# Routing of a pair of batches moved ahead of the next pair's products, in an adaLN block with attention and a mixture of experts

## The chip, the cores and the metric

The kernel runs on one core of a Trainium2 chip. The metric is the device time of one execution in microseconds, from the first to the last instruction and the little that lies around them. PE is the matrix engine, PEld its weight load, DVE the vector engine, ACT the scalar engine, POOL GpSimd, SP the engine that mostly issues DMAs.

## What is computed

Sixteen batches of 256 tokens with 128 features pass one adaLN block. Half of it is attention with its own small MLP, half is a mixture of 32 experts of which each token picks 4:

```python
h = layernorm(x) * (1 + ca) + sa
x = x + ga * attn(h)                 # 16 heads of 8, relative bias, causal; then relu(z@W1)@W2 + y
h = layernorm(x) * (1 + cb) + sb
scores = sigmoid(h @ gate_w.T)                       # [4096, 32]
_, topk_ids = top_k(scores + e_bias, 4)
topk_w = scores[topk_ids] / sum                      # 4 weights a token
a = silu(h @ w1[e]) * (h @ w3[e]) * topk_w           # for the 4 experts e only
x = x + gb * sum_e(a @ w2[e])
```

## The kernel before

Everything is one hand-ordered program: each engine has its own instruction list, engines run their lists in order, and semaphores tie them together. It has four stages.

**Attention** runs first, one batch after the other.

**The turns** follow. Batches go in eight pairs. Turn k has up to three sets of work: `ms` is pair k, whose MLP product is made and added to `X`; `rs` is pair k-1, which is routed; `nxt` is pair k+1, whose first product (`hidden`) is made ahead. Turn 0 has no `rs`, turn 8 only `rs`. Turns 3 to 6 run in a hardware loop, the others are written out. I call the two batches of `ms` m0 and m1, those of `rs` r0 and r1, those of `nxt` n0 and n1. The steps are:

- `hidden` (PE, L1001): eight matmuls of the MLP's first product. ACT makes `relu` of it (L746). `mlp_out` (PE, L1010): sixteen matmuls of the second product. DVE's `mlp_out` (L1437 to L1448) scales it, adds it to `X` and takes statistics.
- `group_stats` (DVE, ends at L1462) makes mean and root for the four token tiles of the pair. ACT's `normal` (L754) then writes the normalised rows to `H2`, DVE's `modulated` (L1470, L1472) scales and shifts them.
- `logits` (PE, L1017 and L1021): transposes `H2`, and after ACT's copy multiplies it by the gate. ACT's `routed` makes the tanh (L762) and the four copies of each row that will be scattered (L764).
- `pick` (DVE, L1483 to L1513): scores, the top 4 experts of each token, their one-hots `OH` (L1499, bf16, 128 x 2 x 4 x 32), the 4 weights.
- `ranks` (PE, L1028): with triangular and all-ones matrices, the place of each token among those of its expert, added up in PSUM bank 6 over the batches. Since `OH` has one matrix for each of the 4 choices, each product is four matmuls; a batch takes 24.
- `place` (DVE, L1523 to L1529): reads the ranks from bank 6 and writes `posi`, the row in the DRAM table `xs` to which each of the 4 copies goes.
- POOL scatters a batch with 8 indirect DMAs (L613) once `posi` is there. `xs` has a region for each expert.

ACT's order in a turn is: relu of m0; routed r1; stage and evacuate m1's transposes (`m_evac`, L742); stage n0; relu of m1; normal m0; normal m1; m_evac of n0; routed m0.

**The experts** come next. Once all 16 batches are ranked, DVE works out from the counts which 128 rows each of 160 tiles takes. Each region is filled up with 128 padding rows behind its last real row, so that a tile that is not full holds rows whose output index is beyond the end and is not written. SP writes 17 and ACT writes 16 of these 72 KB blocks (`pad_zeros`, L327) after the counts are known. Then 40 steps of 4 tiles: SP loads rows from `xs`, PE, ACT and DVE make the expert's product, POOL scatters the output rows to `ys` (L630).

**The sum** over the 4 choices and the output end the kernel.

Of the kernel before, what the change touches and what calls it, by code (L numbers as in the profile page):

```python
# [25 lines left out]
P = 128  # L26
# [15 lines left out]
DW = 144  # L42
# [26 lines left out]
def build(nc, x, ln1_w, Wq, Wk, Wv, rel_bias, scale, Wo, ln2_w, W1, W2, gate_w, w1, w3, w2, e_bias, c, wmod,  # L69
          onehot, out):  # L70
    ctx = ExitStack()
    with ctx:
# [109 lines left out]
        OH = [sb(f"OH{i}", [P, TPB, TOPK, NE], BF16) for i in range(2)]  # L182
        OHT = sb("OHT", [P, TPB, TOPK, NE])
# [21 lines left out]
        rowi = sb("rowi", [1, NE], I32)  # L205
        zeros = L[0][:, 0:DW]
# [13 lines left out]
        def summed_on_pe(b):  # L220
# [102 lines left out]
        def pad_zeros(eng, engine, half):  # L323

            for e in range(half * NE // 2, (half + 1) * NE // 2, 8):
                for row in load_many(engine, rowi, e, DUMMY - P):
                    eng.dma_start(xs[bass.ds(row, P), :], zeros).then_inc(s["zero_done"], 16)  # L327

# [15 lines left out]
        def _(sp):  # L344
# [51 lines left out]

            sp.wait_ge(s["h_ready"], NB)
# [50 lines left out]
        def _(pool):  # L448
# [192 lines left out]
        def _(act):  # L641
# [185 lines left out]
        def _(pe):  # L827
# [197 lines left out]
            def count(at, left, right, start=False):  # L1025

                for k in range(TOPK):
                    last = pe.matmul(bank(6, NE, at * NE), left[:, :], right[:, k, :], start=start and k == 0, stop=True,  # L1028
                                     skip_group_check=True)
                return last  # L1030

            def all_before(n):

                count(0, rest, OH[n % 2][:, 0, :, :])
                return count(0, onesb, OH[n % 2][:, 1, :, :])

            def ranks(b, n):

                pe.wait_ge(s["r_mask"], b + 1)
                if not at(b, 0):  # L1040
                    all_before(n + 1)
                    count(1, rest, OH[(n + 1) % 2][:, 1, :, :])
                count(0, tri, OH[n % 2][:, 0, :, :], start=at(b, 0))
                count(1, onesb, OH[n % 2][:, 0, :, :])
                count(1, tri, OH[n % 2][:, 1, :, :]).then_inc(s["r_rank"], 1)

            def turn(ms, rs, nxt, k):
# [12 lines left out]
                if rs:  # L1060
                    ranks(*rs[1])
# [110 lines left out]
        def _(dve):  # L1172
# [302 lines left out]
            ids = nt1[:, 0:TPB * TOPK]  # L1475
            oht = OHT[:, :, :, :].rearrange("p t k e -> p (t k) e")

            def pick(b, j):

                step = Steps(dve, "rt_s")  # L1480
# [12 lines left out]
                for t in range(TPB):  # L1493
# [8 lines left out]
                                  ).then_inc(s["r_mask"], 1)  # L1502
                dve.wait_ge(s["r_mask"], b + 1)
# [12 lines left out]
                assert step.n == STEPS_R - 2, step.n  # L1516

            def place(b, j):

                step = Steps(dve, "rt_s", start=STEPS_R - 2)  # L1520
                step.at = b * STEPS_R
# [9 lines left out]
                assert step.n == STEPS_R, step.n  # L1531
# [25 lines left out]
            dve.scalar_tensor_tensor(rowi[:, :], iota_e[0:1, :], float(REGION), cnt[0:1, :], ALU.mult, ALU.add  # L1557
                                     ).then_inc(s["rows_ready"], 1)
# [16 lines left out]
            st(dve.tensor_scalar(nt1[:, 0:2], tv[:, 0:2], NE - 0.5, float(P), ALU.is_lt, ALU.mult))  # L1575
            st.wait()
            st(dve.tensor_tensor(nt2[:, 0:2], tile_no[:, :], tv[:, 2:4], ALU.subtract))
            st.wait()
            st(dve.tensor_tensor(nt2[:, 0:2], nt2[:, 0:2], nt1[:, 0:2], ALU.mult))
            st.wait()  # L1580
            st(dve.scalar_tensor_tensor(tv[:, 2:4], tv[:, 0:2], float(REGION), nt2[:, 0:2], ALU.mult, ALU.add))
# [3 lines left out]
            dve.tensor_copy(treg[:, :, :].rearrange("p a b -> p (a b)"), PS[0:1, 1, :]).then_inc(s["t_ready"], 1)  # L1585

# [15 lines left out]
            def y_evac(i, par, buf, turns=None):  # L1602
# [6 lines left out]
                dve.tensor_copy(yidx[par][:, :], tag[buf][:, :, 1]).then_inc(s["y_ev"], 1)  # L1609
# [70 lines left out]
```

## Time and profile before

| | |
|---|---|
| median of 3 runs | 772.16 us (770.06 to 773.45) |
| the profiled execution's own time | 773.28 us |
| its span | 771.5 us |
| busy: PE, PEld, DVE, ACT, POOL | 507.6, 403.4, 439.4, 277.4, 422.6 us |
| mean granted clock of PE | 0.826 of full speed |
| turns (with the first `hidden`) | about 266 to 489 us of the span |
| scatter to `xs` ends, first rows of the experts arrive | 511, 516 us |
| last scatter to `ys` | 738 us |

No engine is busy all the time. The stages follow each other, and in each another engine or a chain through several engines sets the time, so the shares of busy time alone say little about what one change is worth. The profiled execution is 1.1 us above the median of the runs.

### The profile page before, as it was taken

The numbers are of one execution on the slowest core, as the hardware profiler recorded it, in microseconds if no ns is written. First come the engines' busy times: TensorE is split into PE (matmuls) and PEld (weight loads), VectorE is DVE, ScalarE is ACT, GpSimd is POOL, SyncE is SP. The second block draws the span as 40 slices with busy tenths as digits, with TensorE's granted clock in tenths as the row PEclk, the third lists the DMA queues.
The fourth block names the chain that finished last, engine by engine and source line by source line (L and its number), as shares of the span: only waits on it lengthen the run. The fifth ranks groups of instructions, "written<-read, shape, count | busy, mean of one in ns | idle before, by whom it ended". The sixth has DMA issues, their size and how long they took to land.

```text
span 771.5 us, 15393 instructions
## 1 busy us (share of the span) xinstructions
PE 507.6 (66%) x4420; PEld 403.4 (52%) x4421; DVE 439.4 (57%) x1272; ACT 277.4 (36%) x579; POOL 422.6 (55%) x633
## 2 busy tenths in 40 slices
PE   2578888888887655745745663118777888776247
PEld 0245555555555444634644552118677777676236
DVE  5877888888787545665566566504334333333117
ACT  0257777787786422322331332002221212111000
POOL 5565666656651002555554655633777777777720
PEclk9869999999999987676766766559998889879659
DMA  7970000000320500111111111533433333332068
GB/s 220 302 176 3 0 1 0 0 0 0 116 106 3 157 11 20 43 43 51 36 46 42 46 46 40 155 106 101 121 99 94 103 107 108 104 89 66 8 231 313
DMA packets 65758, 63.90 MB, mean 83 GB/s; under 512 B 9853, under 2 KB 57200, under 8 KB 65712
## 3 DMA queue, kind: packets, MB, share of 16 engines
q1 hardware_dynamic: 45680, 40.10, 17.6%
q0 software_dynamic: 9216, 17.86, 7.0%
q10 hardware_dynamic: 10816, 5.38, 2.4%
q8 instruction: 22, 0.36, 0.2%
q14 instruction: 24, 0.20, 0.1%
HBM read 40.86 MB, written 27.67 MB: 89 GB/s over the span
## 4 chain that ended last, share of the span: by engine, by line
PE 26%; issue 26%; DVE 19%; POOL 13%; DMA 7%; ACT 6%; DVEq 2%; POOLq 1%; SPq 0%; ACTq 0%
POOL ys L630 8%; PE PS L1001 6%; DVE L L1246 6%; PE PS L1010 6%; DMA ys<-hid,yidx 3%; PE PS L886 3%; POOL xs L613 2%; ACT hid L746 2%; PE PS L1163 2%; PE PS L1021 2%; PE PS L861 1%; PE PS L909 1%; DMA ys<-YT,yidx 1%; PE PS L1028 1%; POOL QKR L511 1%
## 5 line engine op out<-in xcount | busy, mean ns | idle before, releaser
L613 POOL DMA_INDIRECT xs<-QKT,posi x128 | 123.6, 965 | 150.5 <-issue 100.7
L1246 DVE TENSOR_TENSOR L<-PS,BIAS 128x768 f32<-128x768 f32 x128 | 116.6, 953 | 38.3 <-PE PS L889 32.6
L678 ACT ACTIVATE PR<-L 128x768 f32<-128x768 f32 x128 | 105.9, 842 | 60.9 <-DVE L L1246 58.8
L1094 PE MATMUL PS<-BIAS,V 128*128 x320 | 75.7, 390 | 43.6 <-DVE V L1592 42.7
L630 POOL DMA_INDIRECT ys<-hid,yidx x80 | 78.7, 983 | 45.8 <-issue 25.0
L630 POOL DMA_INDIRECT ys<-YT,yidx x80 | 78.6, 983 | 24.4 <-issue 21.6
L1094 PEld LDWEIGHTS PS<-BIAS,V 128*128 128x128 f32 x320 | 62.1, 222 | 50.8 <-issue 50.8
L793 ACT ACTIVATE L<-PS 128x384 f32<-128x384 f32 x40 | 19.7, 492 | 146.7 <-PE PS L1094 146.7
L886 PE MATMUL PS<-QKT 32*128 32x256 f32 x512 | 47.3, 439 | 27.7 <-DVE L L1246 26.1
L1001 PE MATMUL PS<-YT,w1s 128*128 128x256 f32 x128 | 47.0, 530 | 8.6 <-ACT YT L742 8.6
L1010 PE MATMUL PS<-w2s,hid 128*128 128x128 f32 x256 | 44.8, 346 | 8.5 <-ACT hid L746 8.5
L1028 PE MATMUL PS<-OH,rest 128*128 128x32 bf16 x124 | 8.0, 192 | 62.4 <-DVE OH L1499 60.7
L1606 DVE TENSOR_TENSOR YT<-PS,tag 128x512 f32<-128x512 f32 x20 | 13.8, 692 | 61.7 <-DMA ys<-YT,yidx 61.7
L1606 DVE TENSOR_TENSOR hid<-PS,tag 128x512 f32<-128x512 f32 x20 | 13.8, 692 | 60.5 <-DMA ys<-hid,yidx 60.4
L1010 PEld LDWEIGHTS PS<-w2s,hid 128*128 128x128 f32 x256 | 41.5, 253 | 11.0 <-ACT hid L746 11.0
L886 PEld LDWEIGHTS PS<-QKT 32*128 32x128 f32 x512 | 20.9, 188 | 47.4 <-DVE L L1246 33.6
L1085 PE MATMUL PS<-ident,PR 128*128 128x128 f32 x160 | 30.1, 321 | 22.1 <-DMA PR<-xs 22.1
L909 PE MATMUL PS<-PR,V 128*32 128x256 f32 x512 | 42.1, 400 | 1.5 <-DVE Y L1273 1.1
L1001 PEld LDWEIGHTS PS<-YT,w1s 128*128 128x128 f32 x128 | 33.4, 275 | 15.5 <-ACT YT L742 9.5
L1028 PEld LDWEIGHTS PS<-OH,rest 128*128 128x128 bf16 x124 | 6.7, 110 | 64.4 <-DVE OH L1499 62.1
L1085 PEld LDWEIGHTS PS<-ident,PR 128*128 128x128 f32 x160 | 24.7, 169 | 24.6 <-DMA PR<-xs 23.0
L1437 DVE SCALAR_TENSOR_TENSOR XH<-PS,rstd,YT 128x128 f32<-128x128 f32 x32 | 9.8, 346 | 48.3 <-PE PS L1010 48.3
(237 smaller groups left out, 1160.5 us busy)
## 6 DMA issues: line engine op xcount, KB each, us to landing
PR<-xs SPq DMA_DIRECT2D x160, 72.0 KB
BIAS<-ys SPq DMA_DIRECT2D x12, 512.0 KB, 8.0
modb<-mod_rows SPq DMA_DIRECT2D x1, 4096.0 KB, 14.1
dist_rep<-dist_row SPq DMA_DIRECT2D x4, 768.0 KB, 7.8
X<-in_x ACTq DMA_DIRECT2D x4, 512.0 KB, 6.8
BIAS<-dist_rep SPq DMA_DIRECT2D x4, 512.0 KB, 7.9
xs<-QKT,posi POOLq DMA_INDIRECT x128, 2.3
w2e<-ys SPq DMA_DIRECT2D x4, 512.0 KB, 10.3
```

The lines of the kernel that those rows point to most:

```text
L613: pool.indirect_dma_start(out=xs, out_offset=bass.IndirectOffsetOnAxis(ap=posi[j][:, t * TOPK + k:t * TOPK + k + 1], axis=0), in_=ROWS[j][ ...
L630: pool.indirect_dma_start(out=ys, out_offset=bass.IndirectOffsetOnAxis(ap=yidx[par][:, j:j + 1], axis=0), in_=yo[par][:, j * P:(j + 1) * P ...
L678: act.activation(PR[u % 4][:, :], L[u % 2][:, :], ACT.Exp).then_inc(s["exp_done"], 1)
L886: pe.matmul(bank(S_A + quad, SEQ), KT[par][r, 0:P], QM[par][r, j, :], start=True, stop=True)
L909: pe.matmul(o, V[par][:, 0, h, :], pr[:, (j % 2) * HW:(j % 2) * HW + SEQ], start=True, stop=False, skip_group_check=True)
L1001: last = pe.matmul(bank(1 + ch // 2, SEQ, (ch % 2) * SEQ), w1s[:, ch * P:(ch + 1) * P], mT[n % 2], start=True, stop=True)
L1010: last = pe.matmul(bank(3, P, t * P), hid[n % 2][:, ch, t * P:(t + 1) * P], w2s[:, ch, :], start=(ch == 0), stop=(ch == HID // P - 1))
L1028: last = pe.matmul(bank(6, NE, at * NE), left[:, :], right[:, k, :], start=start and k == 0, stop=True, skip_group_check=True)
L1085: last = pe.transpose(bank(buf % 2, P, j * P), xg[buf][:, j, 0:P], ident[:, :])
L1094: last = pe.matmul(bank(2 + 2 * par + j // 2, 2 * INNER, (j % 2) * 2 * INNER), xgT[par][:, j * P:(j + 1) * P], w13[:, bass.ds(e * (2 * INN ...
L1246: return dve.tensor_tensor(L[u % 2][:, :].rearrange("p (j w) -> p j w", j=2), PS[:, at:at + 2, 0:HW], BIAS[:, u, :].rearrange("p (j w) -> ...
L1606: dve.tensor_tensor(yo[par].rearrange("p (j d) -> p j d", j=XG), bank(6 + par).rearrange("p (j d) -> p j d", j=XG), tag[buf][:, :, 0:1].to ...
```

## The change

Five things change.

1. **DVE** in a turn: before `pick r0, mlp_out m0, place r0, mlp_out m1, group_stats, pick r1, modulated m0, place r1, modulated m1`. After: `pick r0, pick r1, place r0, mlp_out m0, place r1, mlp_out m1, group_stats, modulated m0, modulated m1`.
2. **PE** in a turn: before `logits r1, mlp_out m0, m_transposes m1, ranks r0, hidden m1, m_transposes n0, mlp_out m1, ranks r1, hidden n0, logits m0`. After: `logits r1, ranks r0, mlp_out m0, m_transposes m1, ranks r1, hidden m1, m_transposes n0, mlp_out m1, hidden n0, logits m0`. ACT's order is as it was.
3. **Merged one-hots.** `pick` gets one more DVE instruction, which takes the maximum of `OH` over the 4 choices and writes it to `MH` (128 x 64, bf16). `ranks` multiplies `MH` and takes 4 matmuls in place of 24. It also waits for `pos_ready` of the batch before, since it adds to the bank that `place` reads.
4. **No padding rows behind the counts.** One DMA, issued by SP early in the attention, fills the first 128 rows of each region. A tile that is not full and not the expert's first is moved back to end at the last real row, and the rows that it repeats are sent beyond the end by an index taken from `twice`. DVE gets a few 128 x 64 instructions behind the counts, PE two matmuls, and each expert step an elementwise maximum where a copy of 128 x 4 indices stood.
5. The two batches of a pair get their own `ids` buffer.

```diff
+            sp.wait_ge(s["zero_ready"], 1)
+            sp.dma_start(bass.AP(xs.tensor, 0, [[DW, P], [REGION * DW, NE + 1], [1, DW]]),
+                         pad_row[:, :].unsqueeze(1).to_broadcast([P, NE + 1, DW])).then_inc(s["zero_done"], 16)
...
-            sp.wait_ge(s["zero_ready"], 1)
-            sp.dma_start(xs[DUMMY:DUMMY + P, :], zeros).then_inc(s["zero_done"], 16)
-            sp.wait_ge(s["rows_ready"], 1)
-            pad_zeros(sp, mybir.EngineType.SP, 0)
-            sp.wait_ge(s["zero_done"], 16 * (NE + 1))
...
-            act.wait_ge(s["rows_ready"], 1)
-            act.wait_ge(s["zero_ready"], 1)
-            pad_zeros(act, mybir.EngineType.Activation, 1)
...
             def ranks(b, n):
                 pe.wait_ge(s["r_mask"], b + 1)
                 if not at(b, 0):
-                    all_before(n + 1)
-                    count(1, rest, OH[(n + 1) % 2][:, 1, :, :])
-                count(0, tri, OH[n % 2][:, 0, :, :], start=at(b, 0))
-                count(1, onesb, OH[n % 2][:, 0, :, :])
-                count(1, tri, OH[n % 2][:, 1, :, :]).then_inc(s["r_rank"], 1)
+                    pe.wait_ge(s["pos_ready"], b)
+                    count(0, rest, both(n - 1))
+                    count(0, onesb, MH[:, (n - 1) % GROUP, 1, :])
+                count(0, tri, both(n), start=at(b, 0))
+                count(1, onesb, MH[:, n, 0, :]).then_inc(s["r_rank"], 1)
...
             def turn(ms, rs, nxt, k):
                 if rs:
                     logits(*rs[1])
+                    ranks(*rs[0])
                 if ms:
                     mlp_out(*ms[0])
                     m_transposes(*ms[1])
                 if rs:
-                    ranks(*rs[0])
+                    ranks(*rs[1])
                 if ms:
                     hidden(*ms[1])
                     if nxt:
                         m_transposes(*nxt[0])
                     mlp_out(*ms[1])
-                if rs:
-                    ranks(*rs[1])
...
-                                  ).then_inc(s["r_mask"], 1)
-                dve.wait_ge(s["r_mask"], b + 1)
+                                  ).then_inc(s["r_oh"], 1)
+                dve.wait_ge(s["r_oh"], b + 1)
+                settle(dve)
+                dve.tensor_reduce(MH[:, j, :, :], OH[j % 2][:, :, :, :].rearrange("p t k e -> p t e k"), AX_X,
+                                  ALU.max).then_inc(s["r_mask"], 1)
...
             def turn(ms, rs, nxt, k):
                 if rs:
                     pick(*rs[0])
+                    pick(*rs[1])
+                    place(*rs[0])
                 if ms:
                     mlp_out(*ms[0], 0)
                 if rs:
-                    place(*rs[0])
+                    place(*rs[1])
                 if ms:
                     mlp_out(*ms[1], 1)
                     group_stats(k, 2 * TPB)
-                if rs:
-                    pick(*rs[1])
-                if ms:
                     modulated(*ms[0])
-                if rs:
-                    place(*rs[1])
-                if ms:
                     modulated(*ms[1])
...
-                dve.tensor_copy(yidx[par][:, :], tag[buf][:, :, 1]).then_inc(s["y_ev"], 1)
+                dve.tensor_tensor(yidx[par][:, :], tag[buf][:, :, 1], twice[:, bass.ds(i * XG, XG)], ALU.max
+                                  ).then_inc(s["y_ev"], 1)
```

## Rows read from the trace of the kernel before

**Rows 1.** The page's DMA line, 40 slices of 19.3 us.

```profile
DMA  7970000000320500111111111533433333332068
```

**Rows 2.** Waits, 330 to 467 us: total, times, longest.

```profile
PE PS L1028 <- DVE OH L1499: 41.2, 5, 8.4
```

**Rows 3.** Timeline, end of turn 0 to end of turn 1: start, duration.

```profile
277.92 0.61 DVE L1437 SCALAR_TENSOR_TENSOR XH<-PS,rstd,YT 128x128 f32<-128x128 f32 x2 [3.76 <-PE PS L1010]
...
283.10 0.16 DVE L1462 SCALAR_TENSOR_TENSOR nmr_g<-mean_g,rstd_g 128x4 f32<-128x4 f32 x1
...
285.26 3.43 PE L1001 MATMUL PS<-YT,w1s 128*128 128x256 f32 x8 [7.46 <-ACT YT L742]
...
290.31 0.20 DVE L1483 TENSOR_SCALAR score<-th 128x64 f32<-128x64 f32 x1 [4.43 <-ACT th L762]
...
303.35 0.61 DVE L1437 SCALAR_TENSOR_TENSOR XH<-PS,rstd,YT 128x128 f32<-128x128 f32 x2 [3.06 <-PE PS L1010]
```

**Rows 4.** Timeline of one looped turn.

```profile
357.83 0.61 DVE L1437 SCALAR_TENSOR_TENSOR XH<-PS,rstd,YT 128x128 f32<-128x128 f32 x2 [3.03 <-PE PS L1010]
...
363.66 0.16 DVE L1462 SCALAR_TENSOR_TENSOR nmr_g<-mean_g,rstd_g 128x4 f32<-128x4 f32 x1
...
366.61 3.71 PE L1001 MATMUL PS<-YT,w1s 128*128 128x256 f32 x8
...
371.94 0.20 DVE L1483 TENSOR_SCALAR score<-th 128x64 f32<-128x64 f32 x1 [1.66 <-ACT th L762]
...
374.85 3.76 PE L1010 MATMUL PS<-w2s,hid 128*128 128x128 f32 x16
...
378.62 0.42 PEld L1028 LDWEIGHTS PS<-OH,rest 128*128 128x128 bf16 x4
...
379.52 2.40 PE L1001 MATMUL PS<-YT,w1s 128*128 128x256 f32 x8
...
382.09 0.17 DVE L1529 SCALAR_TENSOR_TENSOR posi<-nt,rk 128x8 int32<-128x8 f32 x1
...
383.03 2.05 PE L1010 MATMUL PS<-w2s,hid 128*128 128x128 f32 x16 [0.90 <-ACT hid L746]
383.11 0.96 POOL L613 DMA_INDIRECT xs<-QKT,posi  x1 [3.12 <-DVE posi L1529]
...
385.23 0.61 DVE L1437 SCALAR_TENSOR_TENSOR XH<-PS,rstd,YT 128x128 f32<-128x128 f32 x2 [2.97 <-PE PS L1010]
```

**Rows 5.** Stretches: length; busy PE, PEld, DVE, ACT, POOL; granted clock, DMA share, GB/s.

```profile
373.50:380.30 6.80, 6.33 (x48) 6.18 (x49) 3.14 (x11) 2.58 (x8) 4.95 (x6) 0.50 0.16 55
380.30:387.10 6.80, 3.88 (x26) 3.22 (x24) 3.17 (x10) 1.02 (x1) 3.08 (x4) 0.99 0.11 35
387.10:394.00 6.90, 0.61 (x23) 0.61 (x24) 5.73 (x32) 1.91 (x5) 4.59 (x5) 0.51 0.19 65
```

**Rows 6.** Groups by form, 330 to 467 us: count, busy, mean ns.

```profile
L1507 DVE TENSOR_REDUCE rk<-OHT 128x8 f32<-128x256 f32 x10 | 4.2, 420 | 0.3
```

**Rows 7.** Timeline from the last `mlp_out` to the last scatter.

```profile
467.10 0.61 DVE L1437 SCALAR_TENSOR_TENSOR XH<-PS,rstd,YT 128x128 f32<-128x128 f32 x2 [3.14 <-PE PS L1010]
...
479.90 0.21 DVE L1483 TENSOR_SCALAR score<-th 128x64 f32<-128x64 f32 x1 [0.79 <-ACT th L762]
...
483.47 0.41 DVE L1523 TENSOR_TENSOR OHT<-OH,PS 128x256 f32<-128x256 bf16 x1
...
484.37 0.17 DVE L1529 SCALAR_TENSOR_TENSOR posi<-nt,rk 128x8 int32<-128x8 f32 x1
...
490.93 10.43 ACTq L327 DMA_DIRECT2D xs<-L  x16
...
492.29 0.96 POOL L613 DMA_INDIRECT xs<-QKT,posi  x1 [1.85 <-issue]
...
509.99 0.96 POOL L613 DMA_INDIRECT xs<-QKT,posi  x1 [0.30 <-issue]
```

**Rows 8.** Waits in the expert steps, 530 to 740 us.

```profile
POOL ys L630 <- issue: 46.6, 148, 1.8
```

More of the change, by code:

```diff
@@ L204, in build @@
         treg = sb("treg", [1, 4, P], I32)
-        rowi = sb("rowi", [1, NE], I32)
-        zeros = L[0][:, 0:DW]
+        pad_row = sb("pad_row", [P, DW])
+        over = sb("over", [P, NE])
+        last_at = sb("last_at", [P, 2, NE])
+        skip = sb("skip", [P, 2])
+        twice = sb("twice", [P, 2 * P])
         xg = [PR[i][:, 0:XG * DW].rearrange("p (j w) -> p j w", w=DW) for i in range(4)]
@@ L321, in load_many @@
                 skip_runtime_bounds_check_because="every entry is clamped where the table is made")[1]
[L323 to L327, printed above, removed]
         def row_stats(dve, step, src):
@@ L1025, in count, with both @@
             def count(at, left, right, start=False):
[L1027 to L1030, printed above, removed]
+                n = right.shape[1]
+                return pe.matmul(bank(6, n, at * NE), left[:, :], right, start=start, stop=True, skip_group_check=True)
+            def both(n):
+                return MH[:, n % GROUP, :, :].rearrange("p t e -> p (t e)")
             def all_before(n):
-                count(0, rest, OH[n % 2][:, 0, :, :])
-                return count(0, onesb, OH[n % 2][:, 1, :, :])
+                count(0, rest, MH[:, n % GROUP, 0, :])
+                return count(0, onesb, MH[:, n % GROUP, 1, :])
             def ranks(b, n):
@@ L1075, in _ @@
             last.then_inc(s["tv_pe"], 1)
+            for j in range(2):
+                last = pe.matmul(bank(0, P, j * P), skip[:, j:j + 1].to_broadcast([P, P]), ident[:, :], start=True, stop=True)
+            last.then_inc(s["tw_pe"], 1)
             pe.wait_ge(s["t_ready"], 1)
+            pe.wait_ge(s["tw_ready"], 1)
             pe.wait_ge(s["ld_e"], 32)
@@ L1473, in modulated @@
                                   ALU.add).then_inc(s["h2_ready"], 1)
-            ids = nt1[:, 0:TPB * TOPK]
+            ids2 = [nt1[:, i * TPB * TOPK:(i + 1) * TPB * TOPK] for i in range(2)]
             oht = OHT[:, :, :, :].rearrange("p t k e -> p (t k) e")
             def pick(b, j):
+                ids = ids2[j % 2]
                 step = Steps(dve, "rt_s")
@@ L1515, in pick @@
                                   wsum[:, :].unsqueeze(2).to_broadcast([P, TPB, TOPK]), ALU.mult)
-                assert step.n == STEPS_R - 2, step.n
+                assert step.n == STEPS_R, step.n
             def place(b, j):
-                step = Steps(dve, "rt_s", start=STEPS_R - 2)
-                step.at = b * STEPS_R
+                ids = ids2[j % 2]
+                step = Steps(dve, "pl_s")
+                step.at = b * STEPS_P
                 dve.wait_ge(s["r_rank"], b + 1)
@@ L1575, in _ @@
             st(dve.tensor_scalar(nt1[:, 0:2], tv[:, 0:2], NE - 0.5, float(P), ALU.is_lt, ALU.mult))
+            for j in range(2):
+                last = dve.scalar_tensor_tensor(last_at[:, j, :], iota_e[:, :], tv[:, j:j + 1], over[:, :],
+                                                ALU.is_equal, ALU.mult)
+            st(last)
             st.wait()
             st(dve.tensor_tensor(nt2[:, 0:2], tile_no[:, :], tv[:, 2:4], ALU.subtract))
+            st(dve.tensor_reduce(rk[:, 0:2], last_at[:, :, :], AX_X, ALU.add))
             st.wait()
-            st(dve.tensor_tensor(nt2[:, 0:2], nt2[:, 0:2], nt1[:, 0:2], ALU.mult))
+            st(dve.tensor_tensor(wsum[:, :], nt2[:, 0:2], nt1[:, 0:2], ALU.mult))
             st.wait()
+            st(dve.tensor_tensor(nt2[:, 0:2], wsum[:, :], rk[:, 0:2], ALU.min))
+            st.wait()
+            dve.tensor_tensor(skip[:, :], wsum[:, :], nt2[:, 0:2], ALU.subtract)
             st(dve.scalar_tensor_tensor(tv[:, 2:4], tv[:, 0:2], float(REGION), nt2[:, 0:2], ALU.mult, ALU.add))
```

24 lines of the change are left out of this document (14 added, 10 removed).

## The prediction

> **What bounds the kernel now.** I read the page first, to see that no engine is full and that the chain that ended last is spread over all of them, so that the stage with the change has to be read by itself. Then the waits of the turns: PE stands for 8.2 us on average (41.2 us in 5) before `ranks r1`, for the one-hots of DVE [rows 2]. That is the stall the reordering is aimed at. The timeline says what it is worth, and what to see there is the loop that each turn closes. I count from T, when DVE takes up `mlp_out m1` (first L1437 behind the second L1010), to S, the first instruction of `pick r0` (L1483), and on to the next T.
>
> A looped turn is 385.23 - 357.83 = 27.4 us [rows 4]. It runs: T to S 14.11 us (statistics end at T + 5.99; `pick r1` to its one-hots; `ranks r1`; `hidden n0` from T + 8.78; `logits m0`); S to the start of `hidden m1` 379.52 - 371.94 = 7.58 us, a run of PE alone (`logits r1`, `mlp_out m0`, `ranks r0`); and from there to the next T 5.71 us (`hidden m1`, relu, `mlp_out m1`). The six turns from 303.35 to 467.10 are 163.75 us, 27.3 each; turn 1, from 277.92, took 25.43 us [rows 3, 7].
>
> **T to S.** PE's stall before `ranks r1` goes. The next to be late is ACT's `m_evac n0`, which stands behind `normal m0` and `normal m1` in ACT's list, and they wait for the statistics. Turn 0 shows just that order, since it has no `rs`: PE stood 7.46 us and began `hidden` at T + 7.34, released by L742, and S came at 290.31 - 277.92 = 12.39 us [rows 3]. There the statistics ended at T + 5.34; in the looped turn at T + 5.99, 0.65 later [rows 3, 4]. So S comes at T + 12.4 in the written-out turns and T + 13.0 in the four looped ones, against 14.1. Of 8.2 us of stall only 1.1 to 1.7 come back.
>
> **S to `hidden m1`.** Before, DVE's `pick r0` ran beside `mlp_out m0` and only the ranks of r0 had to be ready. Now `ranks r1` stands ahead of `hidden m1`, and waits for `pick r1` and, by its new wait, for `place r0`, which DVE's list puts behind both picks. Everything on PE behind it waits too: `hidden m1`, both transposes, `mlp_out m1`, `hidden n0`. An old pick is 483.47 - 479.90 = 3.57 us, a place 484.54 - 483.47 = 1.07 us [rows 7]. The merge of the one-hots is not in the trace. The nearest row is a reduce over the same 256 elements, 0.42 us [rows 6], with 0.04 to the next instruction: 0.46. Below, it could be as short as the 0.20 us of a 64-element instruction [rows 4]; above, twice the row, 0.9, since its inner step is over 32 elements; I take 0.46, the row of the same size. Two picks of 4.03, one place of 1.07 and 0.3 for the hand-over and four matmuls (24 took 379.52 - 378.62 = 0.90 us [rows 4], so 4 about 0.15) make 9.4 us, against 7.6. PE's own run there (`logits r1`, 4 matmuls, `mlp_out m0`, transposes) ends near S + 7.4, so PE now stands about 1.8 us.
>
> The Trainium skill, SBUF — State Buffer, Door 1: The DMA port swizzle, says that SBUF is read in lines of 16 bytes and that each access that goes to a new line pays a penalty. It gives no price for DVE; every element of the merge lies on a new line, which speaks for the upper bound.
>
> **`hidden m1` to the next T, X.** Here the clock decides. In [rows 5] PE was at half speed (0.50, the 1.2 GHz level) while it ran 6.33 of 6.8 us, then at full speed (0.99, 2.4 GHz) for `hidden m1` and `mlp_out m1`, and fell back in the stall. So X was 2.40 + 1.11 for relu + 2.20 = 5.71 us. At half speed `hidden` is 3.4 to 3.7 us and `mlp_out` 3.76 + 0.15 to DVE's start [rows 3, 4]. Now the run ahead of `hidden m1` is shorter and has the 1.8 us hole in it. I take `hidden m1` at half speed, 3.5, and `mlp_out m1` half way between 2.2 and 3.9, 3.1: X = 3.5 + 1.1 + 3.1 = 7.7. The bounds are 5.7 (as before) and 8.7 (both slow).
>
> [...]
>
> **The sum.** Turn 1: 12.4 + 9.4 + 7.7 = 29.5, against 25.4: +4.1. Two written-out turns of 29.5 and four looped ones of 13.0 + 9.4 + 7.7 = 30.1 are 179.4, against 163.75: +15.7. Together +19.8 us.
>
> **The tail.** Behind the last T (467.10) the last scatter began at 509.99, 42.9 us later; POOL was the bound there [rows 7]. Now `pick r1` is no longer ahead of `modulated m0`, which saves about 3.0 of its 3.57 us (ACT's `normal` takes the rest), so S comes at T + 12.8 - 3.0 = 9.8. `posi` of r0 is ready 2 x 4.03 + 1.07 later, at T + 18.9. Pair 6 was placed a turn earlier and its scatters are through. POOL begins 0.85 us later, as in 382.26 to 383.11 [rows 4], and 15 steps of 1.26 us, (509.99 - 492.29) / 14 [rows 7], lead to the last one: T + 38.7. That is -4.2 us; it holds the 1.55 us by which one scatter was late when the 32 padding writes began [rows 7], which are gone.
>
> **Costed at nothing.** The padding writes themselves: they were issued 20 us before the scatters ended, under which they hid. Their replacement, one DMA of 33 x 128 rows of 576 bytes (2.4 MB): it stands last in SP's queue of weight loads, and DMA is idle from slice 4 to slice 10 [rows 1]; without that cover the 16 writes of ACT took 10.4 us [rows 7], so some 20 for all. The extra work behind the counts, about 1.5 us: `posi` of r1 is there 20 us before POOL is through. The maximum in the expert steps: POOL's own pace of issue sets them (148 of its gaps end by issue alone [rows 8]). The two small instructions on POOL at the start: it waits there for `modb`.
>
> So 19.8 - 4.2 = +15.6 us on the execution's own 773.3: 788.9. That execution is 1.1 us above the median of the runs, so I predict 788.
>
> **Rivals.**
> 1. *The clock stays as it was*, X = 5.7: fourteen us less, +1.6 us, 774. For it: a half-speed `hidden` brought the clock up in earlier turns. Against: the hole of 1.8 us.
> 2. *The clock rises earlier and stays up*, so that `hidden n0` is fast as well (3.5 to 2.0) and X is 5.3: looped turns of 26.2, written-out ones of 25.6; seven are 181.6, against 189.2, and with the tail -11.8 us: 760. It decides from a mean turn under (189.2 + 4.2) / 7 = 27.6 us. For it: PE's `mlp_out m1` and `hidden n0` are neighbours in its list. Against: T to T + 7.3 is still idle, by ACT.
> 3. *Both slow*, X = 8.7: seven us more, 795.
> 4. *The merge is dear* (the rule on lines of SBUF), 0.88 instead of 0.46, twice in each of seven turns and once more in the tail: +6.7, 795. The 256-element rows all run along memory, so they don't speak against it.
> 5. *The reordering does nothing*, since PE's stall only moves: 770 to 774 with the tail alone.
>
> **How the numbers follow.** My forecast (783 to 793) has 0.5; rivals 3 and 4 have 0.13 and 0.1, both slower; rivals 1 and 5, 0.17 together, nearly no change; rival 2 has 0.1. Half a per cent, 3.9 us, is about what a measurement of this kernel can tell from none. So faster 0.11, same 0.15, slower 0.74. The range leaves out rival 2 and the case of 3 and 4 together: 771 to 798.
>
> **What would show it.** In the trace after: seven L1437 starts 29 to 30.5 us apart; in each turn the first L1001 released by ACT L742 at T + 7.3 to 8; `ranks` as 4 matmuls; a new PE wait of near 2 us for `posi`; the merge at 0.42 us; the clock at 0.5 in `hidden m1`; the last scatter 38.7 us behind the last T; no L327. Wrong would be: a turn under 27.6 us, a clock near 1 in `hidden m1`, or `pick` below 3.8 us.

## The result, and the profile after

| | before | after |
|---|---|---|
| median | 772.4 us (770.06 to 775.79, 10 runs) | 794.53 us (789.84 to 799.54, 9 runs) |
| the profiled execution's own time | 773.28 us | 795.09 us |
| its span | 771.5 us | 793.2 us |
| mean granted clock of PE | 0.826 | 0.818 |

The changed kernel is slower by 22.1 us: its ratio to the kernel before is 1.0286, with a 95% interval of 1.0258 to 1.0315. I predicted 788 us, a range of 771 to 798, and slower with a chance of 0.74.

The waits of the turns come first, 300 to 470 us of the kernel after: total, times, longest.

```profile
POOL xs L611 <- DVE posi L1531: 51.6, 5, 12.0
PE PS L997 <- ACT YT L741: 46.9, 6, 8.1
PE PS L1024 <- DVE posi L1531: 14.5, 6, 2.8
```

The 8 us for the one-hots of `pick r1` [rows 2] are gone. In their place PE stands 7.8 us on average (46.9 in 6) before `hidden n0`, for ACT's `m_evac n0` (L741), and once more, 2.4 us on average, before `ranks r1`, for `place r0` (`posi`, L1531). POOL now waits up to 12 us for `posi` as well.

The timeline of a looped turn, which answers to [rows 4]. T is the L1434 at 367.59, S the L1481 at 380.41, `hidden m1` the L997 at 390.09, and the next T 398.90.

```profile
367.59 0.61 DVE L1434 SCALAR_TENSOR_TENSOR XH<-PS,rstd,YT 128x128 f32<-128x128 f32 x2 [5.50 <-PE PS L1006]
...
375.41 3.38 PE L997 MATMUL PS<-YT,w1s 128*128 128x256 f32 x8 [7.97 <-ACT YT L741]
...
380.41 0.20 DVE L1481 TENSOR_SCALAR score<-th 128x64 f32<-128x64 f32 x1 [4.02 <-ACT th L761]
...
384.57 0.19 DVE L1481 TENSOR_SCALAR score<-th 128x64 f32<-128x64 f32 x1
...
388.72 0.41 DVE L1525 TENSOR_TENSOR OHT<-OH,PS 128x256 f32<-128x256 bf16 x1
...
389.62 0.17 DVE L1531 SCALAR_TENSOR_TENSOR posi<-nt,rk 128x8 int32<-128x8 f32 x1
...
389.93 0.21 PE L1024 MATMUL PS<-MH,rest 128*128 128x64 bf16 x1 [2.23 <-DVE posi L1531]
...
390.09 3.76 PE L997 MATMUL PS<-YT,w1s 128*128 128x256 f32 x8
...
394.97 3.79 PE L1006 MATMUL PS<-w2s,hid 128*128 128x128 f32 x16 [0.69 <-ACT hid L745]
...
398.90 0.61 DVE L1434 SCALAR_TENSOR_TENSOR XH<-PS,rstd,YT 128x128 f32<-128x128 f32 x2 [5.64 <-PE PS L1006]
...
406.70 3.78 PE L997 MATMUL PS<-YT,w1s 128*128 128x256 f32 x8 [7.95 <-ACT YT L741]
...
412.74 0.20 DVE L1481 TENSOR_SCALAR score<-th 128x64 f32<-128x64 f32 x1 [5.09 <-ACT th L761]
```

Two things are to be seen. From S on, the path is DVE's list, pick, pick, place (380.41 to 389.79), then a hand-over of 0.3 us to PE: 9.68 us, where before it was PE's own run of 7.58. And the `hidden m1` behind that hole takes 3.76 us, where before it took 2.40. Stretches of the same turn, with the columns of [rows 5]:

```profile
382.00:389.00 7.00, 5.25 (x26) 4.85 (x26) 6.01 (x25) 2.13 (x7) 0.00 (x0) 0.50 0.00 0
389.00:394.00 5.00, 4.07 (x14) 3.15 (x14) 3.66 (x12) 0.53 (x2) 2.76 (x3) 0.50 0.10 31
394.00:399.00 5.00, 4.06 (x18) 3.49 (x16) 0.10 (x1) 0.92 (x1) 3.78 (x5) 0.53 0.20 62
399.00:406.60 7.60, 0.00 (x0) 0.00 (x0) 5.26 (x26) 1.86 (x5) 5.77 (x7) 0.71 0.17 58
```

The granted clock stays at 0.50 (the 1.2 GHz level) through `hidden m1` and at 0.53 through `mlp_out m1`, where before it was 0.99 for both; it is higher only in the last stretch, in which PE runs nothing.

That turn is one of three in which both products are slow. In the other four the clock rose before the hole and fell behind it, as in the turn that follows (S at 412.74; `mlp_out m0` and the transposes of m1 run to 419.75, PE waits 2.54 us, `hidden m1` starts at 422.40):

```profile
416.50:419.00 2.50, 2.50 (x14) 2.50 (x13) 2.04 (x13) 0.74 (x3) 0.00 (x0) 0.50 0.00 0
419.50:422.00 2.50, 0.25 (x3) 0.01 (x1) 2.29 (x9) 0.38 (x1) 0.00 (x0) 1.00 0.00 0
423.00:425.50 2.50, 2.50 (x7) 1.94 (x7) 2.13 (x6) 0.41 (x1) 2.17 (x2) 0.50 0.08 30
```

The time at the full clock lay in the hole, where PE ran next to nothing, and `hidden m1` ran at half speed.

The groups by form, 300 to 470 us: count, busy, mean ns of one. The merge is L1503, the reduce from which I priced it L1508.

```profile
L1503 DVE TENSOR_REDUCE MH<-OH 128x64 bf16<-128x256 bf16 x10 | 5.8, 584 | 1.5
L1508 DVE TENSOR_REDUCE rk<-OHT 128x8 f32<-128x256 f32 x10 | 4.2, 420 | 0.3
```

The last turn, which answers to [rows 7]:

```profile
490.94 0.61 DVE L1434 SCALAR_TENSOR_TENSOR XH<-PS,rstd,YT 128x128 f32<-128x128 f32 x2 [5.61 <-PE PS L1006]
...
500.82 0.20 DVE L1481 TENSOR_SCALAR score<-th 128x64 f32<-128x64 f32 x1 [1.78 <-ACT th L761]
...
510.04 0.17 DVE L1531 SCALAR_TENSOR_TENSOR posi<-nt,rk 128x8 int32<-128x8 f32 x1
...
511.05 0.96 POOL L611 DMA_INDIRECT xs<-QKT,posi  x1 [8.18 <-DVE posi L1531]
514.25 0.97 POOL L611 DMA_INDIRECT xs<-QKT,posi  x1 [2.25 <-issue]
...
531.95 0.96 POOL L611 DMA_INDIRECT xs<-QKT,posi  x1 [0.30 <-issue]
```

And the DMA that fills the tables' first rows, on the page's list of issues (its last number is from issue to landing):

```profile
xs<-pad_row SPq DMA_DIRECT2D x1, 2376.0 KB, 20.1
```

**Where the 22 us are.** I split every kernel's turns in the same way, each from its own profiled execution: mean T to S, S to `hidden m1`, and X from there to the next T over the seven turns from the first T to the last; then the tail, from the last T to the last scatter to `xs`. All in us.

Each row is one execution. Those of no_merge, place_early, warm and best_warm were 4.7 to 6.0 us faster than the median of their kernel, so their rows may flatter it; the others lie within 1.8 us of theirs.

| kernel | first T | T to S | S to `hidden m1` | X | seven turns | tail | span |
|---|---|---|---|---|---|---|---|
| before | 277.92 | 13.80 | 7.58 | 5.65 | 189.18 | 42.89 | 771.5 |
| after | 277.37 | 13.28 | 9.68 | 7.55 | 213.57 | 41.01 | 793.2 |
| old_order | 282.27 | 14.55 | 7.20 | 5.26 | 189.08 | 43.41 | 774.8 |
| no_merge | 281.39 | 12.99 | 8.97 | 5.45 | 191.88 | 39.93 | 773.6 |
| place_early | 276.93 | 13.47 | 8.35 | 5.71 | 192.76 | 37.01 | 766.4 |
| evac_early | 281.11 | 10.23 | 9.77 | 7.07 | 189.53 | 41.10 | 773.0 |
| warm | 277.00 | 12.88 | 9.71 | 5.24 | 194.81 | 41.17 | 772.7 |
| warm_hole | 276.35 | 13.29 | 9.69 | 5.24 | 197.54 | 41.16 | 775.7 |
| warm_front | 277.88 | 13.32 | 9.67 | 7.27 | 211.82 | 40.98 | 792.1 |
| evac_place | 278.76 | 10.24 | 8.52 | 5.94 | 172.90 | 37.01 | 749.7 |
| best | 284.68 | 10.18 | 7.48 | 5.55 | 162.46 | 41.03 | 748.5 |
| best_warm | 276.94 | 9.72 | 7.37 | 5.51 | 158.18 | 41.51 | 737.9 |
| best_tail | 277.78 | 9.74 | 7.43 | 5.49 | 158.61 | 41.54 | 739.2 |

After less before: the seven turns cost 24.4 us more, of which S to `hidden m1` is 7 x 2.10 = 14.7, X 7 x 1.90 = 13.3, and T to S gives 7 x 0.52 = 3.6 back. The tail is 1.9 shorter and the first T 0.55 earlier, so the last scatter is 22.0 us later, and the span 21.7 longer. The loss lies in the turns; the time behind the last scatter, with the expert steps, is the same within 0.3 us.

The first T, the end of the attention, lies anywhere from 276.4 to 284.7 us, though from `after` down no kernel of this list changes anything ahead of it, and `before` differs there only in the fill. So single spans are compared with care, and turns rather than spans.

### The profile page after: what moved, and what is told of

Same layout as the page of the kernel before. It is cut to its first block, busy times and chain, and to the rows that moved or that the text cites. A ratio compares the mean times of both kernels' runs of the same rounds, so it can differ in the third digit from the quotient of the medians.

```text
span 793.2 us, 14748 instructions
## 1 busy us (share of the span) xinstructions
PE 517.3 (65%) x4108; PEld 406.4 (51%) x4109; DVE 446.3 (56%) x1292; ACT 277.5 (35%) x579; POOL 423.7 (53%) x635
## 4 chain that ended last, share of the span: by engine, by line
issue 28%; DVE 23%; PE 22%; POOL 14%; ACT 5%; DMA 4%; DVEq 2%; POOLq 1%; SPq 0%; ACTq 0%
POOL ys L629 10%; PE PS L997 6%; DVE L L1246 6%; PE PS L882 3%; PE PS L1006 3%; POOL xs L611 2%; PE PS L1163 2%; PE PS L857 1%; ACT QKT L753 1%; PE PS L905 1%; PE PS L885 1%; POOL QKR L509 1%; ACT hid L745 1%; ACT YT L684 1%; DVE OH L1497 1%
## 5 line engine op out<-in xcount | busy, mean ns | idle before, releaser
L629 POOL DMA_INDIRECT ys<-YT,yidx x80 | 78.6, 983 | 24.4 <-issue 23.2
L997 PE MATMUL PS<-YT,w1s 128*128 128x256 f32 x128 | 54.5, 600 | 55.3 <-ACT YT L741 55.3
L997 PEld LDWEIGHTS PS<-YT,w1s 128*128 128x128 f32 x128 | 37.1, 304 | 64.9 <-ACT YT L741 57.3
L882 PE MATMUL PS<-QKT 32*128 32x256 f32 x512 | 47.6, 441 | 28.9 <-DVE L L1246 27.5
L1006 PE MATMUL PS<-w2s,hid 128*128 128x128 f32 x256 | 49.5, 372 | 7.6 <-ACT hid L745 7.6
L1006 PEld LDWEIGHTS PS<-w2s,hid 128*128 128x128 f32 x256 | 45.9, 277 | 11.2 <-ACT hid L745 11.1
L753 ACT ACTIVATE QKT<-X,nmr_g,rstd_g 128x128 f32<-128x128 f32 (+1 forms) x32 | 13.2, 482 | 68.2 <-DVE nmr_g L1459 60.6
L1085 PEld LDWEIGHTS PS<-ident,PR 128*128 128x128 f32 x160 | 25.1, 172 | 22.1 <-DMA PR<-xs 20.5
L552 POOL TENSOR_SCALAR V<-RAW,rs 128x128 f32<-128x128 f32 x32 | 23.6, 746 | 22.4 <-issue 6.9
L857 PE MATMUL PS<-wqkv,hT 128*128 128x384 f32 x64 | 29.9, 597 | 6.4 <-DVE QKT L1233 4.0
## 6 DMA issues: line engine op xcount, KB each, us to landing
xs<-pad_row SPq DMA_DIRECT2D x1, 2376.0 KB, 20.1
```

The lines of the kernel that those rows point to most:

```text
L629: pool.indirect_dma_start(out=ys, out_offset=bass.IndirectOffsetOnAxis(ap=yidx[par][:, j:j + 1], axis=0), in_=yo[par][:, j * P:(j + 1) * P ...
L857: last = pe.matmul(bank(PRE + t, 3 * D), hT[par][:, t * P:(t + 1) * P], wqkv[:, :], start=True, stop=True)
L882: pe.matmul(bank(S_A + quad, SEQ), KT[par][r, 0:P], QM[par][r, j, :], start=True, stop=True)
L997: last = pe.matmul(bank(1 + ch // 2, SEQ, (ch % 2) * SEQ), w1s[:, ch * P:(ch + 1) * P], mT[n % 2], start=True, stop=True)
L1006: last = pe.matmul(bank(3, P, t * P), hid[n % 2][:, ch, t * P:(t + 1) * P], w2s[:, ch, :], start=(ch == 0), stop=(ch == HID // P - 1))
L1085: last = pe.transpose(bank(buf % 2, P, j * P), xg[buf][:, j, 0:P], ident[:, :])
```

## The experiments

Each is made from the kernel after. Medians stand beside the runs of the kernel before on the same chip.

**old_order: the lists of PE and DVE as before, all other edits kept.**

```diff
                 if rs:
                     logits(*rs[1])
-                    ranks(*rs[0])
                 if ms:
                     mlp_out(*ms[0])
                     m_transposes(*ms[1])
                 if rs:
-                    ranks(*rs[1])
+                    ranks(*rs[0])
                 if ms:
                     hidden(*ms[1])
...
                     mlp_out(*ms[1])
+                if rs:
+                    ranks(*rs[1])
...
-                    pick(*rs[1])
-                    place(*rs[0])
...
-                    place(*rs[1])
+                    place(*rs[0])
...
                     group_stats(k, 2 * TPB)
+                if rs:
+                    pick(*rs[1])
+                if ms:
                     modulated(*ms[0])
+                if rs:
+                    place(*rs[1])
```

> The changed kernel with the order of PE and DVE in a turn put back as it was before; merged one-hots, early padding and the second ids buffer stay. If the order is the cause, nearly all of the 22 us come back: turns of 26.6 to 27.3 us, 766 to 773 us in all. If the merges, the new wait or the padding are the cause, it stays above 785 us.

Measured: 776.54 us, ratio 1.0021 [0.9978, 1.0064]; turns 189.1 us. PE's wait of before is back at full length, 8.7 us on average (300 to 470 us):

```profile
PE PS L1024 <- DVE MH L1504: 52.3, 6, 8.8
```

Under the old order the merge, the padding, the indices and the second `ids` buffer together make no difference that can be measured in the total. Inside a turn they do: T to S is 0.75 us longer than in the kernel before, S to `hidden m1` and X are 0.38 and 0.39 us shorter, and the three cancel. So the loss needs the new order. Whether the order alone makes it, the next run tells.

**no_merge: the new order, but the one-hots as before,** one `OH` for each batch of the pair, no `MH`, 24 matmuls for `ranks`.

```diff
-                return pe.matmul(bank(6, n, at * NE), left[:, :], right, start=start, stop=True, skip_group_check=True)
+                for k in range(TOPK):
+                    last = pe.matmul(bank(6, NE, at * NE), left[:, :], right[:, k, :], start=start and k == 0, stop=True,
+                                     skip_group_check=True)
...
-                dve.tensor_reduce(MH[:, j, :, :], OH[j % 2][:, :, :, :].rearrange("p t k e -> p t e k"), AX_X,
-                                  ALU.max).then_inc(s["r_mask"], 1)
```

> The changed kernel in its new order, but without the merged one-hots: four OH buffers, ranks again as 24 matmuls, no reduce in pick. If the order is the cause: two picks lose 0.6 us each, ranks r1 gains 0.7, so 0.5 us less in a turn, 3 to 4 us in all, 790 to 792 us. If the merge is what costs, over 10 us less, under 784. If the merge pays by its shorter ranks, over 796.

Measured: 780.85 us, ratio 1.0073 [1.003, 1.0116]. That is 9 to 11 us faster than expected for "the order is the cause", and 14 us faster than the kernel after: it falls under what was written down for "the merge is what costs". PE's rows of a turn:

```profile
385.47 0.25 PE L1023 MATMUL PS<-OH,rest 128*128 128x32 bf16 x4 [0.63 <-DVE posi L1527]
...
386.07 1.97 PE L996 MATMUL PS<-YT,w1s 128*128 128x256 f32 x8
```

The picks are shorter by the merge and `ranks r0` fills PE's time with 20 more small matmuls, so the hole ahead of `ranks r1` is 0.8 us on average (5.4 us in 7) in place of 2.4. And `hidden m1` runs at full speed (1.97 us, not 3.76): X is 5.45 (6.63 in the first turn, 5.2 to 5.3 in the other six). I had expected only the 0.6 us a pick.

So the two edits have to be read together. The merge without the new order has a ratio of 1.0021 (old_order), the new order without the merge 1.0073 (no_merge), both together 1.0286; the padding, indices and `ids` edits are in all three. Neither alone costs much; together they open the hole in PE's list, and the clock is lost with it. This run was the first sign of that.

**place_early: `place r0` ahead of `pick r1`,** so that `ranks r1` waits for one pick and not for the place as well.

```diff
                     pick(*rs[0])
-                    pick(*rs[1])
                     place(*rs[0])
+                    pick(*rs[1])
```

> The changed kernel with place r0 put ahead of pick r1 on DVE. If PE's path runs through pick r0, pick r1 and place r0, hidden m1 can start 1.3 us earlier (S + 8.3 in place of S + 9.7), 9 us less in all: 784 to 787 us, and less still if the shorter hole leaves PE's clock up. If the clock alone is the cause and the chain on DVE is not, nothing moves: 792 to 797 us.

Measured: 774.15 us, ratio 0.9992 [0.9959, 1.0024]. That is below the 784 to 787 that were expected from the chain alone, as it was to be if the shorter hole leaves the clock up: this one line takes back all that the change had cost. S to `hidden m1` fell by 1.3 us, X by 1.8. The wait (300 to 470 us) is 1.2 us on average, and with it `hidden m1` is fast in six of seven turns:

```profile
PE PS L1024 <- DVE MH L1503: 8.2, 7, 1.6
```

```profile
379.95 0.20 PE L1024 MATMUL PS<-MH,rest 128*128 128x64 bf16 x1 [1.51 <-DVE MH L1503]
380.07 1.97 PE L997 MATMUL PS<-YT,w1s 128*128 128x256 f32 x8
```

In the sixth turn it is slow, though the wait there is the shortest of the seven:

```profile
435.05 0.23 PE L1024 MATMUL PS<-MH,rest 128*128 128x64 bf16 x1 [0.95 <-DVE MH L1503]
...
435.23 3.76 PE L997 MATMUL PS<-YT,w1s 128*128 128x256 f32 x8
```

So the length of the wait alone does not decide the clock.

In the last turn `posi` of r0 is ready one pick earlier: the tail is 37.0 us.

**evac_early: in ACT's list `m_evac n0` goes ahead of the two `normal`s.**

```diff
                     relu(*ms[1])
-                    normal(*ms[0], k)
-                    normal(*ms[1], k)
                     if nxt:
                         m_evac(*nxt[0])
+                    normal(*ms[0], k)
+                    normal(*ms[1], k)
                     routed(*ms[0])
```

> The changed kernel with ACT's m_evac of n0 put ahead of the two normals. If hidden n0 is late only because of ACT's list, it now starts right behind mlp_out m1, logits m0 no longer wait for it, S comes at about T + 10.5 in place of T + 13.3, and seven turns are 20 us shorter: 771 to 778 us. If something else holds hidden n0 or logits m0, less than 5 us are gained.

Measured: 773.52 us, ratio 0.9963 [0.9922, 1.0004]; S at T + 10.2. PE's wait for L741 is gone, and 3.05 us a turn with it; what is late next is DVE's `modulated` (300 to 470 us):

```profile
PE PS L1013 <- DVE QKT L1469: 35.7, 6, 6.6
```

The hole ahead of `ranks r1` (15.9 us in 7, 2.3 on average) and a slow X (7.07) are near those of the kernel after; in one turn of seven X was 5.17 behind a wait of 2.25 us. So ACT's order and the hole are two costs of their own. With the first one mended the new order only breaks even.

**warm: idle matmuls,** one ahead of `ranks r1` in the hole, four ahead of `hidden n0`. They write a bank that nobody reads. A call of 128x512 leaves two records in the trace.

```diff
+            def warm(n):
+                for _ in range(n):
+                    pe.matmul(bank(7), ident[:, :], w1s[:, :], start=True, stop=True)
...
                     m_transposes(*ms[1])
+                if rs and ms:
+                    warm(1)
                 if rs:
                     ranks(*rs[1])
...
                 if nxt:
+                    warm(4)
                     hidden(*nxt[0])
```

> The changed kernel plus idle work on PE: four 128x512 f32 matmuls into an unused PSUM bank behind mlp_out m1 and one ahead of ranks r1, whose result nobody reads. If the half-speed clock is a cost of its own, hidden n0 falls to 2.0 us, X to 5.2 to 5.7, S comes 1.5 to 2 us earlier, while S to hidden m1 stays at 9.7: turns of 26 to 27.5 us, 21 to 30 us less in all, 765 to 774 us. If the loss is the longer chain on DVE alone, the work added changes nothing or costs its own time: 793 to 800 us.

Measured: 780.15 us, ratio 1.0083 [1.0052, 1.0115]. X fell to 5.24 as expected, but S came only 0.4 us earlier, so the turns are 27.8 us and not 26 to 27.5, and the total misses the 765 to 774 that were expected: `hidden n0` did not fall to 2.0 us but took 2.5 to 3.8. The two places were then tried apart.

**warm_hole** keeps only `warm(1)`, **warm_front** only `warm(4)`.

> The changed kernel with one idle 128x512 f32 matmul on PE, ahead of ranks r1 alone. If the 2.4 us hole ahead of ranks r1 is what leaves the clock low in hidden m1 and mlp_out m1, X falls from 7.6 to about 5.3 by this alone, with hidden n0 still at half speed: turns of 28.2 us, 16 us less in all, 777 to 781 us. If the long idle time in front of hidden n0 sets it, X stays at 7.6 and the total at 792 to 797.

> The changed kernel with the four idle matmuls behind mlp_out m1 alone. If the hole ahead of ranks r1 sets the clock of hidden m1, X stays near 7.5 and only S comes 0.4 to 1 us earlier: 787 to 792 us. If the long idle time in front of hidden n0 sets it, X falls to 5.3 and the total below 782.

Measured: warm_hole 778.63 us, ratio 1.0078 [1.0051, 1.0106]; warm_front 792.11 us, ratio 1.0208 [1.0158, 1.0259]. PE of warm_hole in a turn:

```profile
380.76 1.02 PE L1047 MATMUL PS<-w1s,ident 128*128 128x512 f32 x2
383.34 0.19 PE L1024 MATMUL PS<-MH,rest 128*128 128x64 bf16 x1 [1.56 <-DVE posi L1538]
...
383.45 1.97 PE L997 MATMUL PS<-YT,w1s 128*128 128x256 f32 x8
```

Its stretches ahead of `ranks r1` and behind:

```profile
376.00:383.40 7.40, 5.84 (x31) 5.05 (x31) 6.42 (x26) 1.74 (x5) 0.00 (x0) 0.69 0.00 1
383.40:389.00 5.60, 4.29 (x30) 3.61 (x30) 3.00 (x10) 1.44 (x2) 4.03 (x4) 1.00 0.14 44
```

And the waits of warm_front, 300 to 470 us, with PE's `hidden m1` and `mlp_out m1` of a turn:

```profile
PE PS L1024 <- DVE posi L1537: 15.1, 6, 2.8
```

```profile
390.60 3.66 PE L997 MATMUL PS<-YT,w1s 128*128 128x256 f32 x8
...
395.37 2.05 PE L1006 MATMUL PS<-w2s,hid 128*128 128x128 f32 x16 [0.90 <-ACT hid L745]
```

This pair, after and warm_hole, is the cleanest. In warm_hole `hidden m1` starts no earlier (S to `hidden m1` 9.69 against 9.68) and T to S is the same (13.29 against 13.28). Only X changes, from 7.55 to 5.24, 16.2 us over seven turns, and the median is 15.9 us lower. One call of no use (1.02 us) takes back most of what the change had cost. So the clock in X is a cost of its own. The same kind of matmul at the front of the turn leaves X at 7.27 and T to S at 13.32 against 13.28, where 0.4 to 1 us less was expected.

What of the hole is left behind the idle call in warm_hole is 0.7 to 2.0 us, and `hidden m1` took 1.97 us in all seven turns. Whether the clock was kept by the work that was added or by the shorter wait, these runs do not separate.

**evac_place: evac_early and place_early together.**

> The changed kernel with both edits, place r0 ahead of pick r1 on DVE and m_evac n0 ahead of the normals on ACT. S at T + 10.5, hidden m1 at S + 8.4, X between 5.2 and 7: turns of 24.1 to 26 us in place of 30.5, 755 to 765 us. If the clock goes down by the longer idle time in front of logits m0, X stays above 7 and the total above 765.

Measured: 750.92 us, ratio 0.970 [0.962, 0.978]. That is 4 us faster than the expected 755 to 765; the turns, 24.7 us, are inside what was expected. T to S is 10.24 and S to `hidden m1` 8.52, near the 10.23 and 8.35 of the kernels that have one edit alone; X is 5.94. In two of seven turns `hidden m1` was slow (3.75 and 3.76 us), behind waits of 0.83 and 0.86 us.

**best: a third order.** ACT as in evac_early. PE: `ranks r0` back behind `mlp_out m0`, and `ranks r1` behind `hidden n0`, where its one-hots have long been there. DVE: `pick r0, pick r1, mlp_out m0, place r0, mlp_out m1, group_stats, modulated m0, place r1, modulated m1`.

```diff
                     logits(*rs[1])
-                    ranks(*rs[0])
                 if ms:
...
                 if rs:
-                    ranks(*rs[1])
+                    ranks(*rs[0])
...
                     hidden(*nxt[0])
+                if rs:
+                    ranks(*rs[1])
                 if ms:
```

> A third order. PE: logits r1, mlp_out m0, transposes, ranks r0, hidden m1, transposes n0, mlp_out m1, hidden n0, ranks r1, logits m0. DVE: both picks, mlp_out m0, place r0, mlp_out m1, statistics, modulated m0, place r1, modulated m1. ACT: m_evac n0 ahead of the normals. Neither ranks then waits for DVE on the path: S at T + 10.5, hidden m1 at S + 7.0, X 5.2 to 5.7, turns of 23 us, 30 us less than the kernel before: 742 to 750 us. If PE's clock is down in hidden m1, X is 7 to 8.7 and the total 755 to 768.

Measured: 749.21 us, ratio 0.9649 [0.958, 0.9719]; a turn is 23.2 us. Its longest waits, 300 to 460 us, and PE in a turn:

```profile
ACT QKT L753 <- DVE nmr_g L1460: 53.7, 7, 8.0
PE PS L1013 <- DVE QKT L1470: 43.4, 7, 7.2
```

```profile
374.96 2.05 PE L1006 MATMUL PS<-w2s,hid 128*128 128x128 f32 x16 [0.48 <-ACT hid L745]
...
376.85 1.89 PE L997 MATMUL PS<-YT,w1s 128*128 128x256 f32 x8
...
385.02 0.69 PE L1013 MATMUL PS<-ident,QKT 128*128 128x128 f32 x2 [6.18 <-DVE QKT L1470]
...
390.44 3.76 PE L1006 MATMUL PS<-w2s,hid 128*128 128x128 f32 x16
```

No `ranks` stands in anybody's way, and `hidden n0` runs right behind `mlp_out m1` at full speed. What bounds a turn now is T to S, that is DVE's statistics, ACT's `normal` and DVE's `modulated`. Behind the 6.2 us in which PE waits for them, `mlp_out m0` runs at half speed (3.76 us).

Against evac_place the turns are 10.4 us shorter, but the tail is 4.0 us longer and the first T of this execution came 5.9 us later. The medians, 749.21 and 750.92 us on the same chip, do not tell the two apart.

**best_warm: best, with `warm(4)` ahead of `logits m0`,** in that wait.

> The third order with four 128x512 f32 matmuls of no use behind ranks r1, which keep PE busy until logits m0. If the clock is what keeps that order from its 23 us turns, they are reached here and it is faster than the third order alone by 5 us or more. If the clock was up anyway, or the added matmuls delay logits m0, no gain or a loss of up to 10 us.

Measured: 744.43 us, ratio 0.9616 [0.9556, 0.9676]: by the medians 4.8 us faster than best, by the turns 4.3 us (158.18 against 162.46), three quarters of it (7 x 0.46 = 3.2) in T to S. The intervals of the two ratios overlap, so the medians do not carry this. The turns do so far as two executions can: those of best_tail, which has the same idle matmuls, are 158.61 us. The expected 5 us or more were just missed.

**best_tail: best_warm, and in the last turn `place` of r0 directly behind its pick.**

> The third order with its idle matmuls, and in the last turn alone, which has no products, place r0 right behind pick r0. POOL's last 16 scatters then begin 4 us earlier, as in the kernel with place r0 early (37.0 us from the last T to the last scatter, against 41.0): 4 us less than the third order with idle matmuls, 738 to 742 us. If something else than POOL's start bounds the tail, no change.

Measured: 740.71 us, ratio 0.9561 [0.952, 0.9602]. The median fits, its reason does not: the tail is 41.54 us, as in best_warm (41.51). POOL shows why:

```profile
451.45 0.17 DVE L1539 SCALAR_TENSOR_TENSOR posi<-nt,rk 128x8 int32<-128x8 f32 x1
...
457.45 0.96 POOL L611 DMA_INDIRECT xs<-QKT,posi  x1 [0.30 <-issue]
460.25 0.97 POOL L611 DMA_INDIRECT xs<-QKT,posi  x1 [1.85 <-issue]
...
477.93 0.96 POOL L611 DMA_INDIRECT xs<-QKT,posi  x1 [0.30 <-issue]
```

`posi` was there at 451.45, but POOL had the scatters of pair 6 until 457 us. With turns of 23 us POOL's pace of 1.26 us a scatter (16 of them are 20.2 us) is nearly the bound. The 3.7 us between the two medians are not from this edit as far as the traces show.

## Why the prediction was right, and where its sizes were off

The direction, the place and the mechanism held: 788 forecast, 794.5 measured, inside the range. What it did not see is that the merge and the new order cost together what neither costs alone (no_merge). By the steps:

- **The stall moves on to ACT.** Right. `hidden n0` begins at T + 7.8, released by L741, as turn 0 had shown [rows 3]; evac_early takes that wait away, and T to S with it falls by 3.05 us.
- **T to S, 12.4 and 13.0: too short** by 0.54 us a turn on the mean, 3.8 us in all. `hidden n0` started as forecast, T + 7.82 and T + 7.80 in the two turns shown; S came 5.00 us behind it in the one, which is turn 0's 5.05, and 6.04 in the other. I took turn 0's figure for all turns; in the second of these `hidden n0` took 3.78 instead of 3.38 us, and `logits m0` behind it was slower too.
- **S to `hidden m1`, 9.4: measured 9.68**, 2.0 us over seven turns. DVE's pick, pick, place is the path, the hand-over 0.3 as forecast. The term that was mis-sized is the merge: its row is 0.58 us and not 0.42, and a pick takes 4.16 us (384.57 - 380.41), 0.59 more than the old one and not 0.46. The hole was put at 1.8 us and is 2.4 on average. The merge fell between the row I took (0.46 with its gap) and the doubled one. The Trainium skill, SBUF — State Buffer, Door 1: The DMA port swizzle, speaks of a penalty for each access that starts on a new line of 16 bytes. The trace agrees with its sign: the merge, whose elements lie 64 bytes apart, takes 0.584 us where the reduce along memory over the same 256 elements takes 0.420. It is no doubling, and the two rows also differ in type and in the size of the output, which no run here separates.
- **X, 7.7: measured 7.55.** It is a mean of two kinds: in four turns 6.3 to 6.9 (only `hidden m1` slow), in three 8.7 to 8.8 (both slow). No turn is near 7.7; `mlp_out m1` half way between its two times was a guess, and that it came out so close on the mean is luck. That the new order costs this by the clock, and not in itself, was an argument in the prediction; warm_hole shows it. That the hole is where it is lost agrees with no_merge and place_early, whose holes are 0.8 and 1.2 us on average. But its length alone is no rule: `hidden m1` was slow behind waits of 0.83, 0.86 and 0.95 us (evac_place, place_early) and fast behind 2.25 (evac_early), and in the kernel after the clock rose before the hole in some turns and not in others. What decides in a single turn stays open. Rival 1, the clock as before, is what no_merge and place_early came near to.
- **The tail, -4.2: measured -1.9.** S came at T + 9.9 (9.8 forecast), `posi` of r0 was written at T + 19.3 (18.9) and POOL began 0.84 us later (0.85). From its first to its last scatter are 20.9 us and not the 15 steps of 1.26, 18.9. The step that failed is the 1.55 us of one late scatter, which I put down to the padding writes that began at that moment. They are gone and the gap is still there, 2.25 us instead of 0.30, behind the first scatter of batch 14; it is at the same place in every kernel of the table (1.85 to 2.25). That was a coincidence in one trace taken for a cause. What makes it stays open.
- **Costed at nothing.** Right as a sum. The fill of 2.4 MB took 20.1 us at 44 us of the span (20 estimated), and POOL's first scatter came no later for it, at 300.75 us and 301.31 before. old_order, with all edits but the order, has 1.0021 [0.9978, 1.0064], the merge under the old order included.
- **The whole.** The seven turns were 4.7 us over the forecast (3.8 + 2.0 - 1.1), the tail 2.3 us, and the first T 0.5 us early: 15.6 + 4.7 + 2.3 - 0.5 = 22.1, and the measured shift of the last scatter is 22.0.

Rival 5 (the stall only moves, no more) is refuted by S to `hidden m1` and X; rival 2 by turns of 29.4 to 31.5 us, though best shows that its picture, `hidden n0` right behind `mlp_out m1` at full speed, is to be had once ACT's list is changed as well. Of rival 4, a merge of 0.88 us instead of 0.46, about a third came true (0.59).

## What to carry to other kernels

Moving work to the front of an engine's ordered list moves its producers onto the path of all that stands behind it: write down, for each list, what stands ahead of the item and who is late next, before counting a removed stall as a gain. Here 8 us of stall gave back 0.5 us a turn, because ACT's list had the next late item and because `ranks r1` now pulled two picks and a place into PE's path; with two moves more (ACT's evacuation first, `place r0` ahead of `pick r1`) the kernel is 3.0% faster than before, and with `ranks r1` behind `hidden n0` 3.5%, or 3.8 to 4.4% with the idle matmuls. A hole of some 2 us on PE ahead of dense products can cost about as much by the clock as by its length (X lost 1.9 us a turn, and an idle call gave 2.3 back; S to `hidden m1` lost 2.1), and saving small matmuls while lengthening a pick (the merge) can be what opens it.

## What the runs showed of the hardware that was not expected

- One matmul call with no use (1.02 us, writing 128x512) in a hole of 2.4 us ahead of `hidden m1` brought the granted clock of the stretch behind it from 0.50 to 1.00, and 15.9 us of the median back; four of them ahead of `hidden n0` brought X only from 7.55 to 7.27.
- The granted clock rose and fell apart from the hole: in a turn of the kernel after it was 1.00 through 2.5 us in which PE ran almost nothing and 0.50 while it ran all of the stretches ahead and behind. The length of the hole alone did not decide it: slow behind 0.83 to 0.95 us, fast behind 2.25.
- Fewer matmuls were slower under the new order: 4 for `ranks` and a longer pick (after, 794.5 us) against 24 (no_merge, 780.9 us). Of the 3.1 us between their turns 2.1 are X, that is the clock, and 0.7 S to `hidden m1`.
- Two open points: the gap of 1.85 to 2.25 us behind the first scatter of batch 14, whatever the kernel, and the end of the attention, which lies up to 8.3 us apart between executions.
